# Second attention: one run of 64 head-and-batch units, scores also built the other way round, the second half's side work placed between the units

## The edit

A unit is now one head of one sequence, and the 64 units of both halves run in one unrolled sequence. For each unit the scores are formed twice: queries on the partitions, for the maxima alone, and keys on the partitions, where the negated maxima are added by another product; the exponential is taken twice from there, to fp16 and to float32, and GpSimd subtracts for the low part. The float32 transposes, the copies after them and VectorE's subtraction are gone. The two diagonal blocks are masked by one product of 256 columns. The second half's preparation stands in pieces between the units of the first half, and the first half's output, layernorm and routing between those of the second; both have buffers of their own, and so does a second zero-padded key tile.

```diff
+        KZ1 = [KZ1A, WA[:, 4352:8448].bitcast(F16).rearrange("p (h t) -> p h t", t=HALF)]
+        QT1B = [WA[:, 8448:9216].bitcast(F16).rearrange("p (h t) -> p h t", t=HALF),
+                ARENA[:, 3456:4736].bitcast(F16).rearrange("p (h t) -> p h t", t=HALF)]
+        QK1 = [x.bitcast(F16).rearrange("p (a h n) -> p a h n", a=2, h=2 * H1)
+               for x in (ARENA[:, 1024:3072], WB[:, 6912:8960])]
...
+        def unit(w):
+
+            return w // UN, w % UN // 2, w % 2
...
+        def keys_bank(w):
+
+            return 4 + w % 2
...
+        Q_AT, V_AT, TQ_AT, TK_AT = (3, 9, 15, 20), (5, 14, 20, 25), (10, 16, 22, 27), (12, 18, 24, 29)
+        OUT_AT = UN + 5
...
+            def zeros1(hf, heads):
 
                 pool.wait_ge(proj_done, 2 * NS0)
-                pool.wait_ge(w_lo_pool, READY_C + (2, 5, 8, 8)[i])
-                pool.wait_ge(hid_lo, steps_before(2, 1))
-                k6 = KZ1.rearrange("p (h e) t -> p h e t", e=2)
-                rows = slice(P // 2, P) if i % 2 == 0 else slice(0, P // 2)
-                heads = slice(i // 2 * H1 // 4, (i // 2 + 1) * H1 // 4)
-                pl.memset(k6[rows, heads, i % 2, :], 0.0).then_inc(kz_zero, 1)
-                pool.wait_ge(kz_zero, i + 1)
-                if i == 3:
-                    pool.wait_ge(down_done, STEPS[2])
-                    pl.memset(VB1[:, 0, :, :, DH1:], 1.0).then_inc(ones_set, 1)
-                    pool.wait_ge(ones_set, 1)
-                    pl.memset(VB1[:, 1, :, :, DH1:], 0.0).then_inc(ones_set, 1)
-                    pool.wait_ge(ones_set, 2)
+                for e in range(2):
+                    rows = slice(P // 2, P) if e == 0 else slice(0, P // 2)
+                    pl.memset(even_odd(hf)[rows, heads, e, :], 0.0).then_inc(kz_zero, 1)
+                    zeros[0] += 1
+                    pool.wait_ge(kz_zero, zeros[0])
...
+                for w in range(2 * UN):
+                    pool.wait_ge(exp1_done, w + 1)
+                    pl.tensor_tensor(PT1[:, w % 6, 1, :], PR1[:, w % 3, :], PT1[:, w % 6, 0, :],
+                                     ALU.subtract).then_inc(pt1_lo, 1)
+                    if w - 3 in Q_AT:
+                        rotated1(TPH + Q_AT.index(w - 3))
+                    if w - 5 in Q_AT:
+                        q1_low(TPH + Q_AT.index(w - 5))
+                    if w - 6 in Q_AT:
+                        k1_low(TPH + Q_AT.index(w - 6))
+                    if w == OUT_AT + 6:
+                        turn(6, 0)
 
...
-                if i in (5, 11, 17):
-                    prepare1(i // 6)
-            prepare1(3)
+                if i in (5, 9, 13, 17):
+                    n = (i - 5) // 4
+                    pool.wait_ge(w_lo_pool, READY_C + 2 * n + 2)
+                    pool.wait_ge(hid_lo, steps_before(2, 1))
+                    zeros1(0, slice(2 * n, 2 * n + 2))
+            for i in range(3):
+                pool.wait_ge(yb_out[i], 16 * slot_total(i, 0))
+            zeros1(1, slice(0, 5))
+            ones1()
             turn(4, 0)
-            for i in range(TPH):
-                rotated1(i, i % 2)
-                qk1_low(i, i % 2)
-            turn(4, 1)
-            for i in range(TPH):
-                rotated1(TPH + i, i % 2)
-                qk1_low(TPH + i, i % 2)
-                if i == 1:
-                    turn(6, 0)
-            scatter(6, 0)
+            pool.wait_ge(x_sum, 3 * NB + UPH)
+            pool.wait_ge(rstd_done, norm_count(4, 1) + 1)
+            zeros1(1, slice(5, 8))
+            attention1()
...
-            def step1(hf, p, q):
-                g = NG1 * hf + 4 * p + q
-                if lagged(p, q, 2, P1):
-                    after(act, pv1_done, g - 3)
-                    for i in range(2):
-                        act.wait_ge(pt1_done, 2 * g - 3 + i)
-                        sc.activation(pt1_part(q % 2, 0, i), PS[:, 6 + i, 0:BLK1 * P], ACT.Copy).then_inc(pt1_hi, 1)
-                if lagged(p, q, 0, P1):
-
-                    act.wait_ge(shifted1, g + 1)
-                    bank = 4 if q % 2 else 2 * hf
-                    sc.activation(PR1[:, q % 2, :].rearrange("p (b n) -> p b n", b=2),
-                                  PS[:, bank:bank + 2, 0:384], ACT.Exp, bias=LNSP[:, :],
+            def attention1():
...
+                for w in range(2 * UN):
+                    bank = keys_bank(w)
+                    act.wait_ge(shifted1, w + 1)
+                    after(act, pv1_done, w - 5)
+                    sc.activation(PT1[:, w % 6, 0, :], PS[:, bank, 0:384], ACT.Exp, bias=LNSP[:, :],
+                                  scale=SC1 / SQ ** 2).then_inc(pt1_hi, 1)
+                    after(act, pt1_lo, w - 2)
+                    sc.activation(PR1[:, w % 3, :], PS[:, bank, 0:384], ACT.Exp, bias=LNSP[:, :],
                                   scale=SC1 / SQ ** 2).then_inc(exp1_done, 1)
-
...
+                    if w in V_AT:
+                        values1_high(TPH + V_AT.index(w))
+                    if w - 4 in Q_AT:
+                        qk1_high(TPH + Q_AT.index(w - 4))
+                    if w in TQ_AT:
+                        queries1(TPH + TQ_AT.index(w))
+                    if w in TK_AT:
+                        keys1(TPH + TK_AT.index(w))
+                    if w == 1:
+                    if w == OUT_AT + 1:
+                        turn_high(5, 0)
+                    if w == OUT_AT + 11:
+                        turn_high(6, 0)
+                    if w == OUT_AT + 16:
+                        routing(6, 0)
+                turn_high(5, 1)
...
-            def step1(hf, p, q):
-                g = NG1 * hf + 4 * p + q
-                a = q % 2
-                if lagged(p, q, 0, P1):
-                    dve.wait_ge(scores1, g + 1)
-                    bank = 4 if a else 2 * hf
-                    for qt, cols in ((0, slice(0, P)), (1, slice(P, 3 * P))):
-                        v.tensor_reduce(MB1[:, a, 2 * qt:2 * qt + 2], PS[:, bank:bank + 2, cols], AX.X, ALU.max,
-                                        negate=True).then_inc(shift1_done, 1)
-                item, turned_item = lagged(p, q, 3, P1), lagged(p, q, 2, P1)
-
-                def low(i):
-                    dve.wait_ge(pt1_hi, 2 * g - 3 + i)
-                    v.tensor_tensor(pt1_part(a, 1, i), PS[:, 6 + i, 0:BLK1 * P], pt1_part(a, 0, i),
-                                    ALU.subtract).then_inc(pt1_lo, 1)
-
-                if turned_item:
-                    low(0)
-                if item:
-                    b = 1 - a
-                    o = PS[:, odd_bank(hf) + b, 0:128].rearrange("p (t n) -> p t n", t=4)
-                    r1 = R1[:, b, :].rearrange("p (t n) -> p t n", n=1)
-                    dve.wait_ge(pv1_done, g - 2)
-                    v.reciprocal(r1, o[:, :, DH1:VC1]).then_inc(recip1_done, 1)
-                if turned_item:
-                    low(1)
-                if item:
-                    dve.wait_ge(recip1_done, g - 2)
-                    v.tensor_tensor(O1S[:, TPH * hf:TPH * hf + 4, ds((4 * item[0] + item[1]) * DH1, DH1)],
-                                    o[:, :, 0:DH1], r1.broadcast_to([P, 4, DH1]), ALU.mult).then_inc(o1_done, 1)
+            def keys1(t):
+
+                dve.wait_ge(k1_turned, t + 1)
+                k = PS[0:P // 2, K_BANK, :].bitcast(F16).rearrange("p (h t) -> p h t", t=P)
+                v.tensor_copy(even_odd(t // TPH)[0:P // 2, :, 0, ds(t % TPH * P, P)], k).then_inc(k1_copied, 1)
...
+            def maxima(w):
+                hf, g, i = unit(w)
+                dve.wait_ge(scores1, w + 1)
+                for qt, cols in ((0, slice(0, P)), (1, slice(P, 3 * P))):
+                    v.tensor_reduce(MB1[:, g % 2, 2 * qt + i:2 * qt + i + 1], PS[:, i, cols], AX.X, ALU.max,
+                                    negate=True).then_inc(shift1_done, 1)
+
+            def normalise(n):
+
+                hf, g = n // NG1, n % NG1
+                o = PS[:, value1_bank(g), 0:128].rearrange("p (t n) -> p t n", t=4)
+                r1 = R1[:, g % 2, :].rearrange("p (t n) -> p t n", n=1)
+                dve.wait_ge(pv1_done, 2 * n + 2)
+                v.reciprocal(r1, o[:, :, DH1:VC1]).then_inc(recip1_done, 1)
+                dve.wait_ge(recip1_done, n + 1)
+                v.tensor_tensor(O1S[:, TPH * hf:TPH * hf + 4, ds(g * DH1, DH1)], o[:, :, 0:DH1],
+                                r1.broadcast_to([P, 4, DH1]), ALU.mult).then_inc(o1_done, 1)
 
...
+                for w in range(2 * UN):
+                    if w + 2 < 2 * UN:
+                        maxima(w + 2)
+                    if w >= 5 and w % 2:
+                        normalise((w - 5) // 2)
+                    if w - 1 in Q_AT:
+                        rotate1(TPH + Q_AT.index(w - 1))
+                    if w - 1 in V_AT:
+                        values1_low(TPH + V_AT.index(w - 1))
+                    if w in TK_AT:
+                        keys1(TPH + TK_AT.index(w))
```

(188 more changed lines are left out.)

409 lines of the change are left out of this document (162 added, 247 removed).

## What the kernel has to compute

```python
def _L1_attn_ref(x, W_qkv, W_o):
    B, L, D = x.shape          # 4, 256, 256
    H = 16
    dh = D // H                # 16
    qkv = jnp.einsum('bld,ed->ble', x, W_qkv)
    q, k, v = jnp.split(qkv, 3, axis=-1)
    q = q.reshape(B, L, H, dh).transpose(0, 2, 1, 3)
    k = k.reshape(B, L, H, dh).transpose(0, 2, 1, 3)
    v = v.reshape(B, L, H, dh).transpose(0, 2, 1, 3)
    q = _apply_rope(q)
    k = _apply_rope(k)
    scale = 1.0 / np.sqrt(dh).astype(np.float32)
    att = jnp.einsum('bhqd,bhkd->bhqk', q, k) * scale
    causal = jnp.tril(jnp.ones((L, L), dtype=bool))
    att = jnp.where(causal, att, -jnp.inf)
    p = jax.nn.softmax(att, axis=-1)
    y = jnp.einsum('bhqk,bhkd->bhqd', p, v)
    y = y.transpose(0, 2, 1, 3).reshape(B, L, D)
    return jnp.einsum('bld,ed->ble', y, W_o)
...
x = x + _L1_attn_ref(_layernorm(x, axis=-1), L1_attn_W_qkv, L1_attn_W_o)
x = x + 0.5 * _L1_ffn_ref(_layernorm(x, axis=-1), ...)   # router, top 2 of 8 experts, shared expert
```

## Baseline

| what | value |
|---|---|
| time, 3 runs | median 821.31 us (816.36 to 823.08) |
| profiled execution, its own time | 815.4 us |
| span of that execution | 813.6 us |
| PE busy | 705.7 us (87%) |
| PEld busy | 478.6 us (59%) |
| DVE busy | 617.3 us (76%) |
| ACT busy | 457.0 us (56%) |
| POOL busy | 398.1 us (49%) |

### One profiled run, no edit

The page is one execution under the profiler, slowest core; times in us unless marked ns, Lnnn a source line. Parts: engine busy times, 40 slices in busy tenths (PEclk is TensorE's granted clock), DMA queues, the critical chain, the costliest instruction groups (busy, mean ns, idle before and its releaser), DMA issues. The chain is left out here.

```text
span 813.6 us, 17560 instructions
## 1 busy us (share of the span) xinstructions
PE 705.7 (87%) x5515; PEld 478.6 (59%) x5515; DVE 617.3 (76%) x1436; ACT 457.0 (56%) x1033; POOL 398.1 (49%) x412
## 2 busy tenths in 40 slices
PE   7899869999979999989899899764897598888984
PEld 3555447777636777755555566433785587545652
DVE  5978877778687777789977677644997696676656
ACT  3544667778757787645433266334584475234551
POOL 5644866666656666448627267533006320241440
PEclk8999989999989999999999999977799598999998
DMA  9999999000000000040001233400000010022324
GB/s 367 333 273 243 133 271 67 0 0 0 1 1 1 0 0 0 1 123 2 1 1 66 73 112 113 149 1 1 1 2 1 20 34 2 1 67 79 115 84 168
DMA packets 64945, 59.07 MB, mean 73 GB/s; under 512 B 29106, under 2 KB 59186, under 8 KB 64370
## 3 DMA queue, kind: packets, MB, share of 16 engines
q1 hardware_dynamic: 60706, 47.85, 25.2%
q0 software_dynamic: 3744, 10.26, 3.5%
q10 hardware_dynamic: 432, 0.15, 0.1%
HBM read 27.92 MB, written 30.33 MB: 72 GB/s over the span
## 5 line engine op out<-in xcount | busy, mean ns | idle before, releaser
L1536 PE MATMUL PS<-XT,WA 128*128 128x512 f16 x432 | 100.3, 380 | 0.0
L623 POOL TENSOR_TENSOR ARENA<-ARENA,ST 128x512 f32<-128x512 f32 x64 | 66.6, 1041 | 64.4 <-DVE ST L1315 64.4
L749 ACT ACTIVATE ARENA<-PS 128x512 f16<-128x512 f32 (+1 forms) x48 | 28.5, 593 | 81.1 <-DVE PS L1186 74.9
L1536 PE MATMUL PS<-WA,ARENA 128*128 128x256 f16 (+2 forms) x960 | 68.1, 212 | 5.9 <-DVE ARENA L1198 4.8
L582 POOL DMA_INDIRECT yt_rows<-WA,DIX x46 | 45.1, 981 | 56.0 <-ACT WA L881 42.2
L1536 PEld LDWEIGHTS PS<-WA,ARENA 128*128 128x128 f16 x960 | 56.7, 97 | 21.7 <-DVE ARENA L1198 10.5
L1536 PEld LDWEIGHTS PS<-XT,WA 128*128 128x128 f16 (+1 forms) x432 | 42.3, 98 | 44.1 <-issue 1.0
L1536 PE MATMUL PS<-KVR,ARENA 128*128 (+1 forms) x384 | 59.0, 283 | 8.1 <-DVE ARENA L1287 5.5
L1295 DVE TENSOR_REDUCE ST<-PS 128x2 f32<-128x512 f32 x64 | 43.9, 687 | 26.3 <-PE PS L1536 25.4
L782 ACT ACTIVATE ARENA<-PS,ST 128x256 f32<-128x256 f32 x128 | 59.4, 471 | 7.8 <-DVE ST L1298 7.6
L1536 PE MATMUL PS<-XT,WC 128*128 128x512 f16 x264 | 60.6, 379 | 1.0 <-ACT WA L881 1.0
(11 more groups left out here) (186 smaller groups left out, 1777.0 us busy)
## 6 DMA issues: line engine op xcount, KB each, us to landing
xs_rows<-ROUT SPq DMA_DIRECT2D x2, 9252.0 KB, 50.3
WA<-xs_rows SPq DMA_DIRECT2D x46, 129.0 KB, 2.1
WB<-wb_dram SPq DMA_DIRECT2D x1, 4096.0 KB, 21.6
WC<-wc_dram SPq DMA_DIRECT2D x1, 2304.0 KB, 26.7
WA<-wa_dram SPq DMA_DIRECT2D x4, 512.0 KB, 7.0
WA<-wa_dram SPq DMA_DIRECT2D x1, 2048.0 KB, 12.9
WA<-yt_rows SPq DMA_DIRECT2D x4, 512.0 KB, 4.2
WB<-yt_rows SPq DMA_DIRECT2D x4, 512.0 KB, 5.9
```

The source lines that it names most:

```text
L623: pl.tensor_tensor(pr, pr, rs.broadcast_to([P, 2, S]), ALU.mult).then_inc(norm_done, 1)
L749: sc.activation(HH[r, a, 0, :], hidden_tile(f, hf, j, a), ACT.Copy).then_inc(hid_hi, 1)
L1536: ins = te.matmul(dst, left(a), right(b), start=first and n == 0, stop=last and n == 2, skip_group_check=True)
```

## Forecast, written ahead of the run

TensorE or ScalarE bounds the first 32 units (47 us), VectorE the last 32 (46); with some 3 us of waits, the second attention takes 96 us, not 107. So 820 less 11 is 809 us, range 797 to 819.

## On the chip

The kernel now needs 1.4% less time.

The changed kernel takes 808.12 us (median of 4 runs, 807.49 to 809.05) against 819.89 us (4 runs, 816.36 to 823.08) before: ratio 0.9856, 95% interval 0.9825 to 0.9887, so 1.1 to 1.8% faster. Run again beside other kernels it took 810.36 us (4 runs) against 820.57 us (19 runs), ratio 0.989 (0.9841 to 0.9939). The profiled execution took 808.61 us.

The account below looks back on a forecast made before the run.

Parts of the forecast that it names:

- The loops have little idle time to give; the gain comes from filling the middle.: Second attention: two loops of about 35 us keep TensorE and VectorE busy; 38 us between them leave TensorE half idle.
- the unit's 17 products at 1.04 us: TensorE's matmuls for one unit of the second attention, put at 1.04 us, so about 67 us for 64 units.
- The first 32 units take about 47 us, the last 32 about 46.: Changed second attention: first 32 units about 47 us on TensorE or ScalarE, last 32 about 46 on VectorE.
- My load for ScalarE: Two exponentials perhaps 0.95 us a unit, 61 us in all, plus 18 us of the middle's work, mostly among first 32 units.
- The allowance of 3 us for such waits: Second attention: the engines' waits for each other add some 3 us to the two halves' times.
- The second attention takes about 107 us before.: Stage in the kernel before, 577 to 684 us: two loops of about 35 us and 38 us between them.
- Nothing behind the stage changes.: The part of the kernel after the second attention keeps its time, so the stage's 11 us come off the whole.
- The rival in the prediction: In-order engines stall on lumps: 1.7 us a unit on VectorE, stage 109 us, kernel 823; slower by over 1% given 0.08.

## Review

### Why the prediction came out right, and which of its steps did not

The forecast was 809 us (797 to 819), faster; measured were 808.1 and, repeated, 810.4 us. The direction and the size hold. The account behind them holds only in part, two errors cancelled, and so the closeness of the number is in part luck.

**Main cause of the gain.** The unit of attention became shorter. Before, a quiet step for one head of two sequences was repeated every 2.18 us: 36 matrix products on TensorE, six of them float32 transposes, with TensorE busy for 19.25 us and VectorE for 19.68 of 20. After, a unit of one sequence is repeated every 0.94 us with 17 products. 32 x 2.18 = 69.8 us against 64 x 0.94 = 60.2 us, so 9.6 of the 12.4 us by which the stage (first to last exponential) went from 113.4 to 101.0 us. With the new unit kept and the second half's preparation put back into one block, the stage still took only 104.1 us, its quiet units 0.94 us each and TensorE 97% busy in them. ScalarE's two exponentials (started 0.46 us apart) and GpSimd's subtraction (0.92 us) nearly fill the 0.94 us as well; which of the three sets it was not separated. The new unit was not run in the old order of the stages either, so the 9.6 us rest on the two repeat times.

The other 2.8 us lie at the start of the stage. In the kernel before, VectorE added the second half's expert results in the first two steps and took their statistics, TensorE waited for the maxima behind that, and the granted clock was 0.50:

```profile
566.13 0.87 DVE L1015 SCALAR_TENSOR_TENSOR X<-PS,SG,X 128x256 f32<-128x256 f32 x2
566.91 1.66 DVE L1021 SCALAR_TENSOR_TENSOR X<-WB,WK,X 128x256 f32<-128x256 f32 x4
...
570.61 0.82 PE L1875 MATMUL PS<-MB,IDB 128*128 128x128 bf16 x4 [2.45 <-DVE MB L1400]
```

The changed kernel does this ahead of its first exponential. How much of the rest the clock gave was not separated: the stage spent 32 us at the lower clock before and 5 after.

**"The loops have little idle time to give; the gain comes from filling the middle."** This step failed. The loops had no idle time, but the new form does less on TensorE. I priced the unit's 17 products at 1.04 us; they take 0.91 to 0.94, so 64 units take 60.2 us and not 67. The prediction does not list the terms of the 1.04. Its rows give eighteen value products 0.69 us, 0.038 each, and that alone would account for the difference: nine are done in 0.37 us, of which 0.17 is the length of the last, so they are 0.025 us apart. Filling the middle with the second half's preparation was worth 3.1 us of the stage, and 5 to 7 us by the medians; 2 to 4 us of that stay unexplained (with one tile started a unit earlier the median rose by 3 to 5 us and the stage not at all). The placing of the first half's output, norm and routing between units was not undone alone. But with the slow start set aside on both sides (5.3 and 2.5 us), all that is not quiet steps or units takes 38.3 us in both kernels, so nothing in the stage shows a gain from it.

**"The first 32 units take about 47 us, the last 32 about 46."** The last 32 took 44.8 us, with VectorE 87% busy: right. The first 32 took 56.2 us: wrong by 9. My load for ScalarE was right (46.3 us busy), but a load is not a time. Each tile of preparation goes from TensorE's product through VectorE, GpSimd, ScalarE, GpSimd, TensorE, ScalarE and VectorE, and every link stands at a fixed place in the order of an engine that must also serve the units. These are the waits of units 0 to 31 in the changed kernel (us in total, times, longest):

```profile
DVE MB L1488 <- PE PS L1938: 20.9, 17, 4.5
POOL ARENA L725 <- ACT ARENA L1013: 19.5, 12, 6.3
ACT ARENA L1010 <- PE PS L1957: 5.6, 6, 2.3
...
PE PS L1622 <- ACT WA L946: 3.3, 1, 3.3
...
ACT WA L940 <- PE PS L1912: 3.0, 4, 1.0
ACT WB L927 <- POOL T L690: 2.6, 2, 1.3
```

VectorE stands for 20.9 us because TensorE has no new scores, ScalarE 5.6 us because it has no shifted ones: a circle, fed by the few waits below, in which ScalarE waits for GpSimd's sum or for the transposes. The allowance of 3 us for such waits was the step that failed here. That it is order, in a circle, and not one late engine, is what the failed repairs point to: with one tile started a unit earlier a wait of 4.59 us split into 3.41 and 2.10 and the sum over seven units stayed at 13.50 us (13.54); with the query copies taken from ScalarE the stage grew by 1.5 us; with GpSimd's sum and low parts given to VectorE, by 3.8 (there the two engines also wait for each other, 1.40 us for 0.68); with the transposes moved ahead of the scores, by 6.9. Only several repairs together, GpSimd's sum one unit earlier among them, brought units 0 to 31 to 53.8 us, and the kernel to 805.2. That sum's move took one interval from 3.42 to 1.98 us wherever it was made, but it was never made alone, so it is not excluded that this one late link is most of those 2.4 us.

**"The second attention takes about 107 us before."** It takes 113.4 (114.0 in a second trace). The first loop starts at 567 us, not at 577: I read a stretch at the lower clock, with TensorE half idle, as preparation, while its intervals of 4.34 us were already steps. This error, 6 us too short, cancelled most of the one above: 107 to 96 predicted, 113.4 to 101.0 measured.

**"Nothing behind the stage changes."** Nearly. Behind the last exponential the changed kernel took 135.9 and 133.4 us against 133.1 and 133.3 before, with 30 and 21 us at the lower granted clock against 13. Up to the first expert result it is the same (64.0 us against 64.2), so 0.1 to 2.8 us are given back in the last experts and the end. That the clock is the cause fits all traces (13 us: 133.1 and 133.3; 20 to 22: 133.4 to 134.4; 26 to 30: 135.2 to 136.8) but no experiment set it alone.

**Two costs that were not seen,** both ahead of the stage. Zeroing a second key tile on GpSimd (2.8 us) fell beside two normalisations on VectorE, which took 3.06 us in place of 0.74; started behind them, it left them at 0.74, and the stretch from the last expert result to the first exponential took 48.3 to 50.9 us in three traces (in two of them the zeroing was shorter too), against 50.6 to 53.7 in nine without this repair. And the adding of expert results that was moved there fell beside GpSimd's subtractions: four of VectorE's instructions took 5.13 us in place of the 1.66 in the lines above. No experiment moved these. In the changed kernel:

```profile
545.73 5.13 DVE L1095 SCALAR_TENSOR_TENSOR X<-WB,WK,X 128x256 f32<-128x256 f32 x4
```

**The rival in the prediction**, that lumps of rotation or routing stall all engines, a unit averages 1.7 us and the stage takes 109, did happen in kind: there were lumps of 2 to 4.6 us, and units 0 to 31 averaged 1.76 us. It stayed short of its time because units 32 to 63 averaged 1.40.

### What to carry to other kernels

Price an interleaving by its chain and not by its loads: if pieces of work go through four engines that each work in order and serve a loop besides, they can cost what they cost as a block (23.0 against 24.1 us here), and what is saved is mostly the transition (2.0 us). Recomputing a product in the layout that is wanted can be cheaper than transposing its result: here it took six float32 transposes and VectorE's subtraction out of a loop whose pace TensorE and VectorE set, and 9.6 us with them. When one interval of a pipelined loop is mended, add up its neighbours before believing it. And when work is moved to another stage, look at what it will run beside there: here four VectorE instructions went from 1.66 to 5.13 us.

### What the runs showed of the hardware

- Matrix products of 17 columns with a new 128x128 fp16 weight each followed one another every 25 ns; at 128 columns every 55 to 56 ns and at 256 every 109 ns, at a granted clock of 1.00. The float32 transposes of 128 columns stood 109 ns apart (six in 0.82 us, of which 0.27 is one).
- A GpSimd memset of zeros costs by the element, not by the byte: 64x2560 in fp16 2.23 us, the same bytes as 64x1280 in float32 1.19 us (two in 2.38). The Trainium skill states this of VectorE's memset (VectorE: DVE Perf Modes, Zero memsets can be issued as uint32); here GpSimd does the same.
- Two GpSimd memsets, which only write, held two VectorE `tensor_scalar` of float32 from SBUF to SBUF for their whole length (3.06 us for 0.74; each ended 0.15 us behind its memset).
- A VectorE subtraction with two SBUF inputs that started while GpSimd's reading subtraction was under way ended 0.54 to 0.55 us behind it, whatever was left of it (1.40 us with 0.86 left, 0.99 with 0.45, 0.68 alone). The other way round GpSimd waits: its 0.92 us became 1.09 to 1.40 when VectorE had started first. VectorE's maxima out of PSUM kept their 0.42 us with GpSimd 88% busy.
